# Score fills of two attentions in a common ring of three PSUM banks

**Profiler page.** One profiled execution on the slowest core, in us unless ns is written; L12 is line 12 of the kernel. 1 busy time (PEld: TensorE's weight loads), 2 busy tenths in 40 slices (PEclk: granted clock), 3 DMA queues, 4 the chain that ended last, 5 costly groups with the idle time before them and its releaser, 6 DMA issues. The chain is left out here.

```text
span 1016.5 us, 19465 instructions
## 1 busy us (share of the span) xinstructions
PE 864.0 (85%) x7471; PEld 545.2 (54%) x7471; DVE 650.5 (64%) x1476; ACT 513.2 (50%) x941; POOL 215.7 (21%) x321
## 2 busy tenths in 40 slices
PE   3877889988889888889867687899999999999970
PEld 1444455555555545555543354456557787887760
DVE  2457777577776776776653587667766565665643
ACT  3444556565565565565543144344535555555543
POOL 3112212122211222211120007500001222223234
PEclk9957889788788887787866799999999999999995
DMA  7190000000000000000000126614222232322225
GB/s 216 57 260 7 7 7 6 6 2 6 6 7 6 7 1 6 6 2 1 2 1 1 61 83 208 207 42 135 84 62 48 49 48 48 49 48 45 47 32 170
DMA packets 40552, 53.07 MB, mean 52 GB/s; under 512 B 9488, under 2 KB 35344, under 8 KB 40464
## 3 DMA queue, kind: packets, MB, share of 16 engines
q1 hardware_dynamic: 33312, 42.49, 13.9%
q0 software_dynamic: 7152, 9.34, 5.6%
HBM read 33.14 MB, written 18.68 MB: 51 GB/s over the span
## 5 line engine op out<-in xcount | busy, mean ns | idle before, releaser
L1483 PE MATMUL ps<-wr,xr_hi 128*128 x624 | 129.3, 299 | 0.0
L575 DVE TENSOR_REDUCE c_qs<-ps 128x4 f16<-128x512 f32 x128 | 82.3, 689 | 61.3 <-PE ps L808 61.1
L1185 POOL DMA_INDIRECT acc<-y_sb,xin x39 | 60.8, 1559 | 276.7 <-ACT y_sb L1253 273.6
L575 DVE TENSOR_REDUCE a_qs<-ps 128x4 f16<-128x512 f32 x128 | 83.8, 690 | 42.6 <-PE ps L808 42.5
L1483 PE MATMUL ps<-xg_hi,wsh 128*128 128x512 f16 x320 | 104.4, 389 | 5.8 <-DVE xg_lo L1360 5.8
L1224 ACT ACTIVATE th<-ps 128x384 f32<-128x384 f32 (+1 forms) x118 | 57.2, 485 | 86.9 <-PE ps L1483 79.1
L445 ACT ACTIVATE a_pt<-ps 128x512 f32<-128x512 f32 x128 | 74.9, 602 | 39.9 <-PE ps L833 38.7
L1483 PE MATMUL ps<-wr,xr_lo 128*128 x312 | 93.4, 299 | 0.0
L445 ACT ACTIVATE c_pt<-ps 128x512 f32<-128x512 f32 x128 | 69.9, 599 | 44.5 <-PE ps L833 44.5
L1367 DVE SCALAR_TENSOR_TENSOR th<-th,ps 128x384 f32<-128x384 f32 (+1 forms) x118 | 65.0, 551 | 40.5 <-ACT th L1224 33.2
L1229 ACT ACTIVATE hs<-th 128x384 f16<-128x384 f32 x78 | 36.6, 470 | 79.8 <-DVE th L1370 79.8
(11 more groups left out here) (214 smaller groups left out, 1802.5 us busy)
## 6 DMA issues: line engine op xcount, KB each, us to landing
wst<-in_wx SPq DMA_DIRECT2D x30, 640.0 KB
xs<-zero SPq DMA_DIRECT2D x1, 5031.0 KB, 19.4
xin<-xs SPq DMA_DIRECT2D x39, 129.0 KB, 2.1
a_x<-in_x SPq DMA_DIRECT2D x16, 128.0 KB, 2.0
x_row<-in_x SPq DMA_DIRECT2D x1, 2048.0 KB, 10.5
acc<-x_row SPq DMA_DIRECT2D x4, 512.0 KB
x_row<-acc SPq DMA_DIRECT2D x8, 256.0 KB, 5.1
out<-x_row SPq DMA_DIRECT2D x8, 256.0 KB, 2.1
```

The source lines that it names most:

```text
L575: dve.tensor_reduce(qs[:, c:c + 4, f % 4, USED], t.sc[:, f % 2, :].rearrange("p (j n) -> p j n", j=4), AX.X, ALU.max, negate=True).then_in ...
L1185: pool.indirect_dma_start(acc, bass.IndirectOffsetOnAxis(ap=row, axis=0), y_sb[:, n % 2, :], None, compute_op=ALU.add).then_inc(f_acc, 16)
L1483: ins = pe.matmul(o, l[x], r[y], start=(first and n == 0), stop=(last and n == m - 1), skip_group_check=not (first and last))
```

**Old kernel.**

| quantity | before |
|---|---|
| median of three runs | 1010.87 us (1003.72 to 1021.14) |
| profiled execution: own time, span | 1018.29 us, 1016.5 us |
| TensorE busy over the span | 864.0 us (85%) |
| VectorE busy | 650.5 us (64%) |
| ScalarE busy | 513.2 us (50%) |
| VectorE, maxima of `C`, 128 reductions | 82.3 us, mean 689 ns |
| VectorE, maxima of `A`, 128 reductions | 83.8 us, mean 690 ns |
| ScalarE, exponentials of `A`, 128 | 74.9 us, mean 602 ns |
| ScalarE, exponentials of `C`, 128 | 69.9 us, mean 599 ns |

**Computes.**

```python
x = layernorm(x + self_attention(x))        # 16 heads, each split in two halves: 32 score matrices
x = layernorm(x + cross_attention(x, ctx))  # 32 query heads, 8 key/value heads of 8 channels
x = layernorm(x + mixture_of_experts(x))    # 8 routed experts, 2 of them per token, and 2 shared

# self attention: scores = q k^T * scale + mask; p = softmax(scores)
#   out = p1 v - lam * p2 v, a norm over groups of channels, then the output projection
# cross attention: scores = q k^T / sqrt(8); out = softmax(scores) v
```

**Patch.** The fills of both attentions are listed in the order in which TensorE makes them. Fill number i of that list goes to bank 0, 1 or 3 by i modulo 3, and waits until fill i - 3 has been read. Each attention keeps a bank for `one` (2 and 5), and bank 4 is left unused.

```diff
+RING = (0, 1, 3)
...
+class Fills:
+    def __init__(self, order):
+        self.order, self.place = order, {fill: i for i, fill in enumerate(order)}
+    def bank(self, t, kind, b, f):
+        return RING[self.place[t, kind, b, f] % len(RING)]
+    def wait_bank(self, pe, t, kind, b, f):
+        i = self.place[t, kind, b, f] - len(RING)
+        if i >= 0:
+            t, kind, b, f = self.order[i]
+            pe.wait_ge(t.s_maxed if kind == "max" else t.s_exped, FILLS * b + f + 1)
...
-            t.sc = ps[:, bank:bank + 2, :]
-            t.one = ps[:, bank + 2, :]
+            t.one = ps[:, one, :]
...
-        A = attention_tiles("a_", HEADS, 0)
-        C = attention_tiles("c_", KV, 3)
+        A = attention_tiles("a_", HEADS, 2)
+        C = attention_tiles("c_", KV, 5)
...
+        def list_fills(b, a0, a1, a2, p, c, d):
+            add = lambda t, kind, n, *fs: order.extend((t, kind, n, f) for f in fs)
+            if a2:
+                add(A, "exp", b - 1, 0, 1)
+            if c:
+                add(C, "max", b - 3, 0, 1)
+            if a2:
+                add(A, "exp", b - 1, 2, 3, 4)
+            if c:
+                add(C, "max", b - 3, 2, 3)
+            for f in range(5, FILLS):
+                if a2:
+                    add(A, "exp", b - 1, f)
+                if c:
+                    add(C, "max", b - 3, *((f - 1,) if f < FILLS - 1 else (6, 7)))
+            if a1:
+                add(A, "max", b, 0, 1, 2, 3)
+            if c:
+                add(C, "exp", b - 3, 0, 1, 2, 3)
+            if a1:
+                add(A, "max", b, 4, 5)
+            if c:
+                add(C, "exp", b - 3, 4, 5)
+            if a1:
+                add(A, "max", b, 6, 7)
+            if c:
+                add(C, "exp", b - 3, 6, 7)
+        pipeline(None, list_fills)
+        fills = Fills(order)
+        sc = lambda t, kind, b, f: ps[:, fills.bank(t, kind, b, f), :]
...
             def max_scores(t, b, which):
                 for f in which:
                     if f == 0:
                         pe.wait_ge(t.s_kt_in, b + 1)
-                    if f >= 2:
-                        pe.wait_ge(t.s_maxed, FILLS * b + f - 1)
+                    fills.wait_bank(pe, t, "max", b, f)
...
             def exp_scores(t, b, masked, which):
                 for f in which:
                     if f == 0:
                         pe.wait_ge(t.s_reqt, b + 1)
-                    if f >= 2:
-                        pe.wait_ge(t.s_exped, FILLS * b + f - 1)
+                    fills.wait_bank(pe, t, "exp", b, f)
```

More of the change, by code:

```diff
@@ L103, in build, with attention_tiles @@
         lam_pr, lam_s, lam = sb("lam_pr", [P, 2, HEADS]), sb("lam_s", [P, 2]), sb("lam", [P, 1])
-        def attention_tiles(p, vheads, bank):
+        def attention_tiles(p, vheads, one):
             t = Attention()
@@ L244, in pipeline @@
             body(B + 3, 0, 0, 0, 0, 0, 2)
+        order = []
+        def list_fills(b, a0, a1, a2, p, c, d):
[28 more added lines that the diff above has]
+        sc = lambda t, kind, b, f: ps[:, fills.bank(t, kind, b, f), :]
         NA_STEPS, NC_STEPS = 15, 5
@@ L444, in exps @@
                     act.wait_ge(t.s_expfill, FILLS * b + f + 1)
-                    act.activation(t.pt[:, f, :, :].rearrange("p j n -> p (j n)"), t.sc[:, f % 2, :],
+                    act.activation(t.pt[:, f, :, :].rearrange("p j n -> p (j n)"), sc(t, "exp", b, f),
                                    ACT.Exp, scale=scale).then_inc(t.s_exped, 1)
@@ L574, in maxes @@
                     c = NI * (f // 4)
-                    dve.tensor_reduce(qs[:, c:c + 4, f % 4, USED], t.sc[:, f % 2, :].rearrange(
+                    dve.tensor_reduce(qs[:, c:c + 4, f % 4, USED], sc(t, "max", b, f).rearrange(
                         "p (j n) -> p j n", j=4), AX.X, ALU.max, negate=True).then_inc(t.s_maxed, 1)
@@ L796, in stack_k, with max_scores @@
                 stack_T(t.ks, t.one, t.s_kT)
-            def max_scores(t, b, fills):
-                for f in fills:
+            def max_scores(t, b, which):
+                for f in which:
                     if f == 0:
                         pe.wait_ge(t.s_kt_in, b + 1)
-                    if f >= 2:
-                        pe.wait_ge(t.s_maxed, FILLS * b + f - 1)
+                    fills.wait_bank(pe, t, "max", b, f)
                     r = slice(SLOTS * (f % 4), SLOTS * (f % 4) + USED)
@@ L807, in max_scores @@
                         c = NI * (f // 4) + j
-                        ins = pe.matmul(t.sc[:, f % 2, j * P:(j + 1) * P], t.qm[r, c, :], t.kt[r, c, :],
+                        ins = pe.matmul(sc(t, "max", b, f)[:, j * P:(j + 1) * P], t.qm[r, c, :], t.kt[r, c, :],
                                         start=True, stop=True)
@@ L817, in restack, with exp_scores @@
                 stack_T(t.qs, t.one, t.s_reT)
-            def exp_scores(t, b, masked, fills):
-                for f in fills:
+            def exp_scores(t, b, masked, which):
+                for f in which:
                     if f == 0:
                         pe.wait_ge(t.s_reqt, b + 1)
-                    if f >= 2:
-                        pe.wait_ge(t.s_exped, FILLS * b + f - 1)
+                    fills.wait_bank(pe, t, "exp", b, f)
                     if masked:
-                        pe.matmul(t.sc[:, f % 2, :].rearrange("p (j n) -> p j n", j=NI), id16[:],
+                        pe.matmul(sc(t, "exp", b, f).rearrange("p (j n) -> p j n", j=NI), id16[:],
                                   mask4[:].unsqueeze(1).to_broadcast([P, NI, P]), start=True, stop=False,
@@ L832, in exp_scores @@
                         c = NI * (f // 4) + j
-                        ins = pe.matmul(t.sc[:, f % 2, j * P:(j + 1) * P], t.kt[r, c, :], t.qt[r, c, :],
+                        ins = pe.matmul(sc(t, "exp", b, f)[:, j * P:(j + 1) * P], t.kt[r, c, :], t.qt[r, c, :],
                                         start=not masked, stop=True, skip_group_check=masked)
```

**Predicted.** It took TensorE's fixed order of steps in the attention stage as the bound, each fill waiting for the engine that empties its bank. 14 x 2.1 is 29 us, added to 1011: 1040 us, range 1024 to 1054.

**Outcome.** Run time went up by 3.5%.

The changed kernel takes 1045.02 us (median of 10 runs, 1041.68 to 1046.7); the kernel before took 1011.72 us beside it (10 runs, 1002.1 to 1021.14). The ratio is 1.0349, with a 95% interval of 1.0316 to 1.0381: 33.3 us more. The profiled execution after took 1043.33 us. The one of before (1018.29 us) was among the longer ones of its kernel, so the two spans differ by only 25.0 us.

A forecast was written before the change was run, and what follows sets the result against it.

The forecast's parts named there:

- Cross max fill 3 is put off by about 0.8 us by self exponential 3: Attention stage: cross max fill 3, written at 282.1 before, now needs self exponential 3, ending at 282.98; about 0.8 us later.
- The mixing moves by about 1 us, self exp fill 7 by 2.3, and the projection by 2.1, since 0.2 come back: Behind cross fill 3: VectorE's mixing about 1 us later, fill 7 about 2.3, awaiting cross fill 4; some 0.2 come back.
- The second half of a step costs next to nothing, since TensorE waits for VectorE's maxima there anyway: Second half of a step: the ring costs next to nothing; TensorE already waits for VectorE's maxima, 10.1 us in eight steps.
- The strongest way to no change: Later waits in a step absorb 1.25 us (10.1/8) per step; 14 x 0.85 leaves 12 us, 1023 us; within 2%: 0.14.
- 14 steps at 2.1 us make 29 us: Both kinds of fills meet in 14 steps of the attention stage; 14 x 2.1 is 29 us, added to 1011.

**Why the prediction was right, and which of its terms were not.**

The change put the score fills of both attentions into one ring of three PSUM banks. The time went from 1011.7 to 1045.0 us, and the main cause is a chain of two waits in the first half of each pipeline step. The cross attention's max fill 3 must wait until ScalarE has taken self exponential 3, because that used its bank. TensorE takes its work in order, so the transposes behind that fill start late, and so does VectorE's mixing that needs them. VectorE takes cross maximum 4 only after the mixing. The self attention's exp fill 7, which now uses the bank of just that cross fill, waits for it, and the value products and the projection wait behind fill 7. With these two waits alone added to the old kernel, all four banks kept, the time was 1.0276 times that of before (1.0234 to 1.0319); fill 7's wait alone gave 1.0068, cross fill 3's alone 0.9968. With a fourth bank in the first half of a step alone the loss was gone (0.9944).

The Trainium skill, page "PSUM — Partial Sum Buffer", section "Engine vs sequencer instructions", says that matrix products start and complete in program order. The trace agrees: the transposes began at 265.29 us, right behind the held-up cross fill of 264.96, though ScalarE had finished their inputs at 264.42.

Point by point:

- *Cross max fill 3 is put off by about 0.8 us by self exponential 3.* It held: TensorE sat idle 0.55 us before it, and with this wait alone added to the old kernel the projection came 0.79 us later in a step.
- *The mixing moves by about 1 us, self exp fill 7 by 2.3, and the projection by 2.1, since 0.2 come back.* It held in order and size: 0.92, 2.22 and 1.99 us. These are counted from the cross value products of one step in either trace, from where on both ran at the full clock. From the step's first product they are 0.39 us smaller, as that step of before began at the lower clock.
- *The second half of a step costs next to nothing, since TensorE waits for VectorE's maxima there anyway.* It held: 17.53 us before, 17.52 after. The trace showed 12.6 us of new waits in that half between 100 and 500 us. With four banks in the first half the same 12.6 us were still there and the kernel lost nothing; with four banks in the second half alone it still took 1.0284 times the time before.
- *The strongest way to no change: those later waits absorb 1.25 us of each step's delay.* They absorbed nothing. VectorE's work there begins with TensorE's first fill of that half, so the whole half moved with it.
- *14 steps at 2.1 us make 29 us.* This is the term that was off: the delay of a step was right, but the time is not 14 times it. Twelve full steps cost 20.2 us more in all, 1.7 each, at a granted clock of 0.86 where it had been 0.83. The steps at the two ends cost 7.0 and 5.0 us, at a clock of 0.66 where it had been 0.82, and 0.72 where it had been 0.80. The sum left the clock out. The full steps cost less than it had for them and the end steps more, so that 1040 us came so near 1045 is in part luck.

The time lost is not the sum of what the waits cost alone, although the delays are. From the value products to the projection, at the full clock, cross fill 3's wait alone made the old kernel's 10.77 us longer by 0.79, fill 7's by 1.13, and both by 1.93; the ring by 1.99. Yet with either wait alone the 12 full steps took no longer, 368.3 and 367.1 us against 369.3, while less of them ran at the lower clock: the granted clock was 0.89 and before 0.83. Most of them took about 30.7 us at that clock, where the steps of before at 0.88 or 0.89 took 29.3 to 29.9. With both waits it was 0.87, and the steps took 383.5 us. So a single wait was not free at a like clock, and neither was the ring with four banks in the first half, which kept 0.51 us of the delay at a clock of 0.85. With cross fill 3's wait alone the higher clock was no accident of one trace: over whole executions it was 0.882 to 0.895 in the nine of 1013 to 1022 us, and 0.866 to 0.877 in the 13 of the kernel before beside them. With fill 7's alone the two ranges overlap (0.870 to 0.890 against 0.851 to 0.879).

Why the clock falls for longer in some steps is not settled by these traces. So the chain is shown as the cause of the delay and, by the two waits alone, of most of the loss; how the 33 us divide into waiting and lower clock is read from one trace of each kernel only. Also open is 0.6 to 0.7% by which the changed kernel is slower than the old one with both waits, as the intervals of the two ratios touch; in their traces the step ahead of the full ones took 34.7 us in the ring and 27.7 with both waits, as before.

**What to carry to other kernels.**

When two streams of work share a ring of buffers, each fill waits for the engine that empties the fill a ring's length back, and that may be the other stream's engine. List these pairs, and look on the timeline for the one whose reader sits behind a long chain; here it was one maximum behind VectorE's mixing, and moving that one fill to a bank of its own took the ratio from 1.0349 to 1.0109. A wait in the list costs only what the next wait behind it would not have taken: 12.6 us of new waits for VectorE cost nothing, since TensorE would have waited for the same work at its next fill. And judge a wait over a stretch in which the granted clock is the same in both traces: single waits that put off each step by 0.79 and 1.13 us left the whole time within 1%, as the clock changed too. The Trainium skill, page "Perfetto Trace Analysis", section "Optimization Strategy", says that a gap that comes back steadily on the engine that should be full can mean too little SBUF or PSUM. The trace agrees for the gap of fill 7 (12 times, 10.5 us) and not for the gap of the second half (13 times, 12.6 us), which a fourth bank only moved to other rows.

**What the runs showed of the hardware.**

TensorE's granted clock went between its two levels, 2.4 and 1.2 GHz, in every full step of both kernels (0.74 to 0.89 of 2.4 GHz on average). In the changed kernel TensorE was busy 1.42 of 3 us before it fell, waiting for VectorE, and it then stayed at 1.2 GHz well into the next step, though TensorE was busy all the time at 294 us. Three stretches of 3 us; the columns are the length, the busy time of PE, PEld, DVE, ACT and POOL, the granted clock as a part of 2.4 GHz, and DMA:

```profile
279.00:282.00 3.00, 1.42 (x14) 0.96 (x14) 2.92 (x10) 1.78 (x4) 0.91 (x1) 0.99 0.00 0
282.00:285.00 3.00, 2.65 (x32) 2.00 (x30) 2.90 (x10) 1.65 (x3) 2.53 (x6) 0.50 0.01 3
294.00:297.00 3.00, 3.00 (x23) 1.56 (x18) 1.29 (x2) 1.09 (x2) 0.00 (x0) 0.50 0.00 0
```

The Trainium skill, page "TensorE: Matmul & The Clock Gate", section "HAM oscillation — how this bites in real kernels", says that waits which come back in every round can make the clock fall again and again. The rows agree that it fell behind a stretch of waiting.

A longer wait did not always mean a longer step. With cross fill 3's wait alone most full steps took 30.7 or 30.8 us at a clock of 0.89, as with fill 7's wait alone, and the 33.4 us steps of before were absent; before, the steps went from 29.3 to 33.4 us, 30.8 on average. What holds the steps at that length is not shown here.
